# Channel mix with its product transposed, the sum of x1 on TensorE, five B products in every batch on GpSimd

### What does this kernel compute?

```python
h  = layernorm(layernorm(x)) * ln_gamma + ln_beta
xin, z = split(h @ in_proj_w.T)                       # 256 channels each
xc = silu(causal_conv(xin, conv_w) + conv_b)          # 4 taps
dt, B, C = split(xc @ x_proj_w.T, [8, 24])            # 16 states
dt = softplus(dt @ dt_proj_w.T + dt_proj_b)
h_s[l] = exp(dt*A_s)[l] * h_s[l-1] + (dt*xc*B_s)[l]   # for each state s
y  = (sum_s h_s * C_s + xc*D) * silu(z)
x1 = x + layernorm(layernorm(x) + y @ out_proj_w.T)

n  = layernorm(x1);  p = shift_by_one_token(n)
r  = sigmoid((mu_r*n + (1-mu_r)*p) @ W_r.T)
k  = square(relu((mu_k*n + (1-mu_k)*p) @ W_k.T))
out = x1 + layernorm(r * (k @ W_v.T))
```

### What was edited?

Four things change. `by_pool` gives GpSimd the B products of states 0, 3, 6, 8 and 12 in every batch, where odd batches left state 3 to VectorE. The sum of x1 leaves GpSimd: TensorE adds the scaled `x1` and `xr` by two products with the identity (`x1_sum`), and ScalarE writes the sum back to `x1` (`x1_out`). Gate and value products are made with channels on partitions, as one 512-wide product (gate: two) in place of four (eight) of 128; VectorE gates into `oT`, TensorE turns it (`o_tr`), ScalarE writes it to `o` (`o_out`); batches 13 and 14 keep the old form. At the start VectorE's work is put in another order, and at the end GpSimd multiplies the last two of its steps by halves, VectorE adds the last state of half 0 itself, and the normalization of batch 13 goes from VectorE to ScalarE. Some places in the tables move.

```diff
-    "dtu": (-6, 0), "x1_add": (30, 0), "out_add": (71, 0),
+    "dtu": (-6, 0), "out_add": (71, 0),
...
+    ... "x1_scale": (27, 0), "x1_out": (30, 0), "o_out": (54, 0), ...
-    ... "dt0": (-11, 0), "dt1": (-10, 0), "front_tr": (-23, 0),
+    ... "dt0": (-10, 0), "dt1": (-10, 1), "x1_sum": (27, 1), "o_tr": (53, 0), "front_tr": (-23, 0),
...
 def by_pool(t):
-    return t > 0 and t % S in POOL_STATES and (t // S % 2 == 0 or t % S != POOL_STATES[1])
+    return t > 0 and t % S in POOL_STATES
...
             for t in range(FIRST, STEPS):                      # GpSimd
-                if 0 <= t < STEPS - 2:
+                if 0 <= t < STEPS - 3:
...
-                u = unit_at("x1_add", t)
-                if u is not None:
-                    pool.wait_ge(x1_scaled, u + 1)
-                    x_ready(pool, u)
-                    nc.gpsimd.tensor_tensor(x1[:, u % X1_RING], x1[:, u % X1_RING], xr[:, u % X_RING],
-                                            ALU.add).then_inc(x1_made, 1)
...
+                u = unit_at("x1_out", t, slot)                 # ScalarE
+                if u is not None:
+                    evacuate("x1_sum", u, x1[:, u % X1_RING].rearrange("p j d -> p (j d)"), ACT.Identity)
+                u = unit_at("o_out", t, slot)
+                if u is not None:
+                    wait(act, out_stored[u % 2], 16 * (u // 2))
+                    evacuate("o_tr", u, o[:, u % 2].rearrange("p j d -> p (j d)"), ACT.Identity)
...
+            for j in range(TILES):                             # ScalarE, end
+                made = nc.scalar.activation(o[:, KEPT[0] % 2, j], o[:, KEPT[0] % 2, j], ACT.Identity,
+                                            bias=kept_shift[:, j:j + 1], scale=late_r[:, 8 + j:9 + j])
+            made.then_inc(kept_n13, 1)
...
-                    nc.vector.scalar_tensor_tensor(out=o[:, u % 2], in0=gates[:, 0], scalar=1.0,
-                                                   in1=misc[b][:].rearrange("p (j d) -> p j d", d=P),
-                                                   op0=ALU.add, op1=ALU.mult).then_inc(drained[b], 1)
+                    if u > 0:
+                        dve.wait_ge(filled[bank_of("o_tr", u - 1)], count_of("o_tr", u - 1))
+                    nc.vector.scalar_tensor_tensor(out=oT[:], in0=gates[:, 0].rearrange("p j d -> p (j d)"), scalar=1.0,
+                                                   in1=misc[b][:], op0=ALU.add, op1=ALU.mult).then_inc(drained[b], 1)
...
+            dve.wait_ge(last_y, 1)                             # VectorE, end
+            dve.wait_ge(dve_last_prod, HALVES)
+            nc.vector.tensor_tensor(prod[:, t % PROD_RING, 0], y_acc[:, 0], prod[:, t % PROD_RING, 0], ALU.add).then_inc(last_sum, 1)
...
-            for j in range(TILES):
-                kept = KEPT[0] % 2
-                scaled_o = nc.vector.tensor_scalar(o[:, kept, j], o[:, kept, j], late_mean[:, 8 + j:9 + j],
-                                                   late_r[:, 8 + j:9 + j], ALU.subtract, ALU.mult)
-            scaled_o.then_inc(kept_n13, 1)
             dve.wait_ge(last_tanh, 1)
...
-                    for j in range(TILES):                     # TensorE
+                    if u not in KEPT:
+                        last = nc.tensor.matmul(dst[:], mix_wT[:, 2], key[:], start=True, stop=True)
+                    for j in range(TILES if u in KEPT else 0):
...
+                u = unit_at("x1_sum", t, slot)
+                if u is not None:
+                    pe.wait_ge(x1_scaled, u + 1)
+                    x_ready(pe, u)
+                    dst = bank_free("x1_sum", u)
+                    nc.tensor.matmul(dst[:], ident[:], x1[:, u % X1_RING].rearrange("p j d -> p (j d)"), start=True, stop=False)
+                    nc.tensor.matmul(dst[:], ident[:], xr[:, u % X_RING].rearrange("p j d -> p (j d)"), start=False,
+                                     stop=True).then_inc(filled[bank_of("x1_sum", u)], 1)
+                u = unit_at("o_tr", t, slot)
+                if u is not None:
+                    evacuated("value", u)
+                    dst = bank_free("o_tr", u)
+                    for j in range(TILES):
+                        last = nc.tensor.transpose(dst[:, j * P:(j + 1) * P], oT[:, j * P:(j + 1) * P], ident[:])
+                    last.then_inc(filled[bank_of("o_tr", u)], 1)
...
-                    for j in range(TILES):
+                    if u not in KEPT:
+                        nc.tensor.matmul(dst[:], mix_now[:, 0], fT[:, 1:L + 1], start=True, stop=False)
+                        last = nc.tensor.matmul(dst[:], mix_before[:, 0], fT[:, 0:L], start=False, stop=True)
+                    for j in range(TILES if u in KEPT else 0):
```

More of the change, by code:

```diff
@@ L48 @@
     "x_load": (-64, 0), "bc_store": (-11, 0), "out_store": (72, 0),
-    "dtu": (-6, 0), "x1_add": (30, 0), "out_add": (71, 0),
+    "dtu": (-6, 0), "out_add": (71, 0),
     "hn": (-26,1), "ht": (-23, 1), "conv_out0": (-19, 0), "conv_out1": (-17, 0), "z_out0": (-16, 0),
     "z_out1": (-15, 0), "silu": (-14, 1), "low": (-12, 0), "soft": (-9, 1), "dtu_copy": (-2, 1),
-    "x_scale": (13,1), "v_out": (21, 1), "x1_scale": (27, 0), "f_scale": (44, 1), "ft": (47, 1), "key_out": (49, 0), "key_sq": (49, 1),
+    "x_scale": (13,1), "v_out": (21, 1), "x1_scale": (27, 0), "x1_out": (30, 0), "o_out": (54, 0), "f_scale": (44, 1), "ft": (47, 1), "key_out": (49, 0), "key_sq": (49, 1),
     "tanh": (50, 1), "o_scale": (69, 0),
@@ L58 @@
     "bn_attn": (23, 1),
-    "value": (50, 1), "xproj": (-13, 0), "outproj": (20, 0), "dt0": (-11, 0), "dt1": (-10, 0), "front_tr": (-23, 0),
+    "value": (50, 1), "xproj": (-13, 0), "outproj": (20, 0), "dt0": (-10, 0), "dt1": (-10, 1), "x1_sum": (27, 1), "o_tr": (53, 0), "front_tr": (-23, 0),
     "conv0": (-21, 0), "conv1": (-19, 0), "back_tr": (46, 1), "key": (48, 0), "z0": (-17, 1), "z1": (-16, 1),
@@ L71 @@
     ("outproj", 14): (243, 0), ("v_out", 14): (243, 1), ("bn_attn", 14): (244, 0), ("take_o", 12): (245, 0),
-    ("bn_out", 12): (245, 2), ("log_var", 18): (244, 1), ("rstd", 18): (244, 1), ("shift", 18): (243, 0),
-    ("x1_scale", 14): (245, 1), ("x1_add", 14): (245, 0), ("bn_mid", 14): (248, 0), ("f_scale", 13): (246, 1),
+    ("bn_out", 12): (247, 0), ("log_var", 18): (244, 1), ("rstd", 18): (244, 1), ("shift", 18): (243, 0),
+    ("x1_scale", 14): (245, 1), ("x1_sum", 14): (246, 0), ("x1_out", 14): (246, 1), ("o_tr", 12): (245, 1), ("o_out", 12): (246, 0), ("bn_mid", 14): (248, 0), ("f_scale", 13): (246, 1),
     ("back_tr", 13): (248, 0), ("ft", 13): (247, 1), ("key", 13): (248, 1), ("key_out", 13): (248, 0), ("key_sq", 13): (249, 0),
@@ L78 @@
     ("key_sq", 14): (252, 1), ("gate", 14): (252, 0), ("tanh", 14): (253, 0), ("value", 14): (253, 0),
-    ("z0", 0): (-11, 1), ("z1", 0): (-9, 1), ("z_out0", 0): (1, 0), ("z_out1", 0): (2, 1), ("dtu_copy", 0): (1, 1),
-    ("log_var", 2): (2, 1), ("rstd", 2): (3, 0), ("shift", 2): (3, 0), ("bn_front", 3): (4, 2),
-    ("hn", 2): (7, 1), ("log_var", 3): (6, 1), ("rstd", 3): (7, 0), ("shift", 3): (6, 0), ("bn_front", 4): (9, 0),
+    ("z0", 0): (-11, 1), ("z1", 0): (-9, 1), ("z_out0", 0): (1, 0), ("z_out1", 0): (2, 0), ("dtu_copy", 0): (1, 1),
+    ("log_var", 2): (2, 1), ("rstd", 2): (3, 0), ("shift", 2): (3, 0), ("bn_front", 3): (9, 0),
+    ("hn", 2): (7, 1), ("v_out", 0): (22, 1), ("log_var", 3): (10, 1), ("rstd", 3): (11, 0), ("shift", 3): (10, 0), ("bn_front", 5): (39, 2),
     ("front_tr", 1): (-11, 0), ("ht", 1): (0, 1), ("conv0", 1): (-10, 0), ("conv1", 1): (-8, 0),
-    ("z0", 1): (-6, 1), ("z1", 1): (-5, 1), ("conv_out0", 1): (2, 0), ("conv_out1", 1): (3, 1), ("z_out0", 1): (4, 0),
-    ("z_out1", 1): (4, 1), ("silu", 1): (4, 1), ("xproj", 1): (5, 1), ("low", 1): (6, 0), ("bc_store", 1): (7, 0),
+    ("z0", 1): (-6, 1), ("z1", 1): (-5, 1), ("conv_out0", 1): (2, 1), ("conv_out1", 1): (3, 1), ("z_out0", 1): (3, 1),
+    ("z_out1", 1): (4, 0), ("silu", 1): (4, 1), ("xproj", 1): (5, 1), ("low", 1): (6, 0), ("bc_store", 1): (7, 0),
     ("dt0", 1): (6, 1), ("dt1", 1): (7, 0), ("soft", 1): (8, 1),
@@ L92 @@
                               "silu", "dtu")} | {"hn": 2, "bn_front": 3, "log_var": 2, "rstd": 2}
-AFTER = {"x_scale": LAST, "v_out": LAST, "take_o": KEPT[0], "bn_out": KEPT[0], "o_scale": KEPT[0], "out_add": KEPT[0], "out_store": KEPT[0]} | {
-    name: LAST for name in ("gate_y", "outproj", "take_v", "bn_attn", "x1_scale", "x1_add", "bn_mid", "f_scale", "back_tr",
+AFTER = {"x_scale": LAST, "v_out": LAST, "take_o": KEPT[0], "o_tr": KEPT[0], "o_out": KEPT[0], "bn_out": KEPT[0], "o_scale": KEPT[0], "out_add": KEPT[0], "out_store": KEPT[0]} | {
+    name: LAST for name in ("gate_y", "outproj", "take_v", "bn_attn", "x1_scale", "x1_sum", "x1_out", "bn_mid", "f_scale", "back_tr",
                             "ft", "key", "key_out", "key_sq", "gate", "tanh", "value")}
@@ L102 @@
             PLACED[(name,) + MOVED.get((name, u), (S * u + offset, slot))] = u
```

(106 more changed lines are left out.)

### Where does the old version spend its time?

How to read it: one execution, slowest core, us unless ns; L and a number is a source line. 1 busy time by engine, 2 the same in 40 slices (tenths; PEclk the granted TensorE clock), 3 DMA queues, 4 the chain that set the end, 5 groups by cost and what they waited for, 6 DMA issues and landing times.

```text
span 900.3 us, 9229 instructions
## 1 busy us (share of the span) xinstructions
PE 826.5 (92%) x2450; PEld 399.1 (44%) x2450; DVE 875.7 (97%) x928; ACT 717.4 (80%) x1222; POOL 842.6 (94%) x410
## 2 busy tenths in 40 slices
PE   8987988999999999999999999999999999978996
PEld 5433434444444534444353444535344453533443
DVE  6998899999999999999999999999999999999997
ACT  5887778878887888888888888887888788877774
POOL 2998799998999999999999999999999999999993
PEclk9998999999999999999999999999999999999999
DMA  4645444544544545555455544454544444555421
GB/s 129 220 161 181 141 146 151 186 155 164 177 163 160 174 155 192 159 175 167 152 180 174 189 165 152 147 189 163 173 164 166 153 166 160 177 157 170 159 70 36
DMA packets 55798, 144.40 MB, mean 160 GB/s; under 512 B 5146, under 2 KB 22594, under 8 KB 55746
## 3 DMA queue, kind: packets, MB, share of 16 engines
q1 hardware_dynamic: 54098, 143.78, 48.3%
q10 hardware_dynamic: 1648, 0.03, 0.1%
HBM read 138.55 MB, written 5.24 MB: 160 GB/s over the span
## 4 chain that ended last, share of the span: by engine, by line
DVE 41%; issue 23%; POOL 14%; ACT 13%; PE 7%; DMA 2%; DVEq 0%; POOLq 0%; ACTq 0%; SPq 0%
DVE h L890 26%; POOL prod L413 9%; DVE dbu L784 9%; ACT da L717 3%; PE y_acc L1067 3%; POOL dbu L424 2%; ACT hn L524 2%; ACT L540 2%; ACT dt L493 2%; DVE bn L774 1%; DVE yg L795 1%; DMA bc<-bc_scratch 1%; PE misc L1151 1%; POOL dtu L432 1%; ACT L544 1%
## 5 line engine op out<-in xcount | busy, mean ns | idle before, releaser
L413 POOL TENSOR_TENSOR prod<-h,bc 128x1024 f32<-128x1024 f32 x254 | 596.6, 2378 | 36.4 <-DVE h L890 34.9
L890 DVE TENSOR_TENSOR_SCAN h<-da,dbu 128x512 f32<-128x512 f32 x512 | 593.4, 1202 | 11.6 <-ACT da L717 10.5
L1067 PE MATMUL y_acc<-prod,ident 128*128 128x512 f32 x1024 | 481.2, 600 | 30.3 <-POOL prod L413 30.0
L717 ACT ACTIVATE da<-dt,neg_a 128x512 f32<-128x512 f32 x512 | 348.3, 686 | 144.6 <-DVE h L890 142.8
L1067 PEld LDWEIGHTS y_acc<-prod,ident 128*128 128x128 f32 x1024 | 185.8, 190 | 264.2 <-issue 181.8
L784 DVE TENSOR_TENSOR dbu<-dtu_ps,bc 128x1024 f32<-128x1024 f32 x183 | 219.1, 1198 | 0.0
L424 POOL TENSOR_TENSOR dbu<-dtu,bc 128x1024 f32<-128x1024 f32 x71 | 168.7, 2376 | 0.0
L1151 PE MATMUL misc<-hT,tap_wT 128*128 128x512 f32 (+1 forms) x240 | 115.8, 596 | 3.1 <-ACT hT L493 2.0
L1151 PEld LDWEIGHTS misc<-hT,tap_wT 128*128 128x128 f32 x240 | 44.5, 190 | 63.8 <-issue 50.3
L1104 PE MATMUL misc<-xz,xp_wT 128*128 128x512 f32 x60 | 32.1, 662 | 23.7 <-ACT gates L673 16.2
L432 POOL TENSOR_TENSOR dtu<-dt,xz 128x1024 f32<-128x1024 f32 x15 | 35.7, 2377 | 0.0
(11 more groups left out here) (183 smaller groups left out, 749.8 us busy)
## 6 DMA issues: line engine op xcount, KB each, us to landing
bc<-bc_scratch SPq DMA_DIRECT2D x127, 1024.0 KB, 5.3
xr<-in_L_attn_x SPq DMA_DIRECT2D x16, 256.0 KB, 3.1
out<-o SPq DMA_DIRECT2D x15, 256.0 KB, 5.0
bc_scratch<-low SPq DMA_DIRECT2D x16, 64.0 KB, 5.0
bc<-bc_scratch SPq DMA_DIRECT2D x1, 512.0 KB, 4.1
h<-in_L_attn_in_proj_w SPq DMA_DIRECT2D x2, 128.0 KB, 3.6
out<-v SPq DMA_DIRECT2D x2, 128.0 KB, 2.2
out_w<-in_L_attn_out_proj_w SPq DMA_DIRECT2D x1, 128.0 KB, 3.9
```

Of the source, the lines that this page charges most:

```text
L413: nc.gpsimd.tensor_tensor(prod[:, t % PROD_RING], h[:, t % H_RING], c_row(t), ALU.mult).then_inc(prod_made, 1)
L717: nc.scalar.activation(da[:, half], dt[:, u % 2, half], ACT.Exp, scale=neg_a[:, half, s:s + 1]).then_inc(da_made, 1)
L890: nc.vector.tensor_tensor_scan(h[:, t % H_RING, half], da[:, half], dbu[:, t % DBU_RING, half], 0.0, ALU.mult, ALU.add).then_inc(scanned, 1)
L1067: last = nc.tensor.matmul(y_acc[:, half], ident[:], prod[:, t % PROD_RING, half], start=False, stop=(s == S - 1))
```

### How long did it take before?

| | before |
|---|---|
| time, median of 3 runs | 901.47 us (901.42 to 901.94) |
| the profiled execution's own time | 902.07 us |
| its span | 900.3 us |
| VectorE (DVE) busy | 875.7 us, 97% |
| GpSimd (POOL) busy | 842.6 us, 94% |
| TensorE (PE) busy | 826.5 us, 92% |
| ScalarE (ACT) busy | 717.4 us, 80% |
| chain that ended last | DVE 41%, issue 23%, POOL 14%, ACT 13%, PE 7% |
| scans' waits for `da` of ScalarE, 100 to 850 us | 3.9 us |
| GpSimd's `prod` waits for scans, 100 to 850 us | 15.2 us |

### Did it help?

The edit cost 3.9% of the run time.

| | before | after |
|---|---|---|
| time, median of 4 runs each on one chip | 901.71 us | 937.89 us (935.47 to 938.08) |
| ratio, 95% interval | | 1.0389 (1.0376 to 1.0403) |
| span of the profiled execution | 900.3 us | 933.7 us (its own time 935.47 us) |
| VectorE busy | 875.7 us | 868.6 us |
| GpSimd busy | 842.6 us | 843.7 us |

A forecast was written before the change was run, and what follows sets the result against it. The prediction took VectorE to set the pace, with GpSimd close behind. Sum: 901.5 - 9.0 (B products) + 2.0 (waits) + 0.5 (ScalarE, TensorE) - 1.5 (ends) = 893.5 us, range 886 to 903.

The forecast's parts named there:

- the term of 0.5 us in all: ScalarE's two added evacuations a batch and TensorE's extra sums and transposes may hold up an exponential now and then: plus 0.5 us.
- The other term for waits: VectorE and GpSimd, nearly equal in load and coupled by rings, will not pack perfectly: plus 2 us for waits.
- the wider gate product was to pay for most of the sums: On TensorE, wider gate and value products were to mostly pay for extra sums and transposes; inside the 0.5 us term.
- The strongest way to the other side: Two new fills share two PSUM banks; TensorE waits, state sums come late: 1 us a batch, about 907 us; slower 0.16.
- 9.0 were forecast: VectorE loses the eight B products it made in odd batches, 9.6 us, or about 9.0 us given overlap.
- GpSimd's load stayed: GpSimd takes over B products, 19.1 us, and gives up fifteen sums of x1, 19.7 us; its load stays.
- the 1.5 forecast for both ends: Batch 13's normalization leaves its place before the last gating, and last products are reordered: 1.5 us saved for the ends.
- 53.6: Time in us of one batch in the middle of the run before the change, as the prediction took it.

### Why was the prediction wrong?

The prediction was 893.5 us, 886 to 903; measured were 937.89 us.

**The main cause.** TensorE goes through its instructions in order, and between the convolutions of the two channel halves (conv0 and conv1) and the gate product it has little time to spare. The new sum of x1 (`x1_sum`) stands between conv0 and conv1 and takes one turn of the two PSUM banks: conv1 falls into the bank of conv0 and cannot start before ScalarE has evacuated it, which ScalarE's own schedule does only some two steps ahead of conv1's evacuation. From there TensorE has the four taps of conv1 and two state sums (`prod` into `y_acc`) to do, 6.9 us (459.00 to 465.93 us), and ScalarE, ready after 6.04 us in the kernel before, finds conv1 only 8.02 us after conv0. It waits, makes the next `da` late, and VectorE's scans stand still, 44.6 us in all. The bank order alone, put into the kernel before with no other change, took 938.89 us; with the sum ahead of conv0 and without its wait the changed kernel took 899.73 us with all its added work. Without the wait alone, the sum left at its place, it took 942.23 us.

The Trainium skill, PSUM — Partial Sum Buffer (Engine vs sequencer instructions), says that matmuls start and complete in program order. The trace agrees: the state sum behind conv1's first tap starts at 459.93 us, right behind it, though GpSimd was not what it waited for.

**The parts of the loss.** A middle batch took 53.44 us before and 56.06 us after, 2.62 us more; over the 13 batches in which conv1 follows a sum of x1 that came to 33 us (84.75 to 780.21 us before, 87.26 to 815.99 us after). With the sum's wait taken away, or its work, a batch at full clock took 55.6 us in either case, and with the bank order alone, at full clock, 55.5 us. So the bank order holds the batch at 55.5 us, 2.0 us above the kernel before (some 26 us in 13 batches), and the sum's wait and work add the last 0.5 us. The kernel that only lacks the wait and the one that has only the bank order are no faster in all: TensorE's single wait is longer in them (2.2 and 2.5 us), and in about half of their batches, though not in the others with the same wait, the granted clock was lower behind it (57.3 and 57.15 us a batch).

**The step that failed** is the term of 0.5 us in all for the new work of ScalarE and TensorE, which was to hold up an exponential (`da`) now and then. Measured, the scans' waits for `da` came to 44.6 us in place of 5.0 (100 to 880 us), and the 13 batches took 33 us longer though VectorE had less to do. The other term for waits, 2 us between VectorE and GpSimd, is not the one: in the same stretch the scans waited 0.6 us for GpSimd. The 0.5 us was set from ScalarE's mean load and from a load of TensorE that was read wrong: the wider gate product was to pay for most of the sums, but its eight narrow products took 1.78 us before (454.78 to 456.56 us) and the two wide ones take 1.72 us (474.95 to 476.67 us), so that the sum is 1.72 us on top. TensorE's busy time rose by 29.3 us (826.5 to 855.8). Cutting the sum's products to 32 columns gave 9 us back.

**The strongest way to the other side came nearest**: two new fills in two banks and a TensorE that waits in order for their evacuation, at 1 us a batch; slower had a chance of 0.16. It was 2.0 us a batch by the banks alone, and by another path. There the state sums were to come late and GpSimd and the scans to wait for them, but GpSimd waited for state sums only 0.2 us (100 to 880 us); TensorE waited for the evacuation of conv0, and what came late was conv1 and, in ScalarE's order, `da`. Listing the order of the fills around conv0 and conv1 would have shown that conv1 changes its bank.

**What was right.** VectorE lost its eight B products (219.1 to 209.6 us, 9.5 us where 9.0 were forecast), and 7.1 us in all; GpSimd's load stayed (843.7 against 842.6 us); the end after the last scan came down from 23.7 to 21.8 us, 1.9 us against the 1.5 forecast for both ends. The start was missed: the first gating of `y` (`yg`) comes at 87.26 us in place of 84.75, since the first batch's scans wait 5.8 us for `da` in place of 3.3 (20 to 90 us). With the sum ahead of conv0 and without its wait, so without most of the waits in the middle, the change is worth 2 us (899.73 us, ratio 0.9975), 6 us less than was forecast. A batch of the kernel before took 53.44 us and not 53.6, which enters no term of the sum. And the fifth B product on GpSimd seems to pay nothing where the sum stays there: with the sum put back alone the kernel took 906.54 us, ratio 1.0045, and GpSimd, busy for 859.5 us, set the pace.

**What stays open** is how much the wait for the scaled x1 costs at its own place without the bank order, and so whether another bank for conv1 would have been enough. With the scaling and the sum one step earlier, where the bank is free, the kernel took 952.9 us, a loss of 51 us: TensorE waited 43.4 us for the scaled x1, the scaling itself held up a scan by 0.67 us a batch, and the clock was lower in most batches. So it is no harmless wait, but its share is not shown.

### What carries over to other kernels?

A new use of buffers that go in turn moves every later user by one: write the order of the fills down around the new one, and ask of each whose evacuation it now waits for. On an engine that works in order, a stretch without idle time is judged by the latest moment at which each result is wanted, not by its mean load: 2.4 us of waiting on TensorE in a batch of 56 held up two other engines. An experiment that changes only the order, with no instruction more, tells such a cause from the work that came with it.

### What did the runs show of the hardware?

TensorE's clock fell after some single waits of 2.2 to 3.2 us, and not after others as long. With the true sum ahead of conv0, TensorE had no product from 454 to 457 us, and the granted clock of the next 4 us was 0.57, mostly the lower of its two levels (1.2 and 2.4 GHz): the sum's first pair of products took 2.08 us in place of 1.13. With the bank order alone the wait was 2.5 us in every batch; in about half of the batches the four products of the next state sum took some 3.4 us, such a batch had a mean clock of 0.97 and took 57.15 us, and in the others they took 1.88 us, and the batch 55.47 us at 1.00. So the length of the wait alone does not tell whether the clock falls. In the changed kernel, whose waits are 1.48 and 0.93 us, the middle batches stayed at 1.00.

The Trainium skill, TensorE: Matmul & The Clock Gate (What's actually happening), has the lower level as the default state, from which activity releases the engine; the trace agrees, with 0.57 behind the wait and 1.00 in the next window, 461 to 465 us.
